# A two-layer transformer kernel: second attention scores two units in four row groups, expert biases together, last chunk in halves, idle products

## The chip, the cores and the metric

One NeuronCore of one Trainium2 chip runs the whole program. The metric is the device time of one execution in microseconds (us). Before the change it was 1590.81 us, the median of 3 runs (1589.78 to 1597.4). What the text calls a difference that can be told is 0.5%, about 8 us.

## What is computed

The input x has 16 batches of 256 tokens with 128 channels, float32. Four sub-layers follow each other, each as `x = x + layernorm(f(layernorm(x)))`:

1. a first attention (16 heads, three branches, gated),
2. a first feed-forward layer, in which each of 32 experts picks tokens by its gate,
3. a second attention with 8 heads and 2 key/value groups,
4. a second feed-forward layer: 8 experts, each token weighs two of them, and a shared expert of width 256.

The third and the fourth are the ones that the change touches most:

```python
scores = jnp.einsum('bqhrd,bkhd->bhrqk', q, k) * scale
scores = jnp.where(causal, scores, jnp.finfo(scores.dtype).min)
probs = jax.nn.softmax(scores, axis=-1)
y = jnp.einsum('bhrqk,bkhd->bqhrd', probs, v)
...
outs = jax.vmap(expert)(w1, b1, w3, b3, w2, b2)     # h @ w2e.T + b2e
y = jnp.einsum('etd,te->td', outs, gate_dense)
z = silu(xt @ ws1.T + bs1) * (xt @ ws3.T + bs3) @ ws2.T + bs2
```

## The kernel before

The program is written engine by engine (TensorE, VectorE, ScalarE, GpSimd and the DMA queue), each a stream of instructions in order, with semaphores between them. The order of the work is the order in which the Python loops write it; no scheduler moves anything.

**First feed-forward layer** (`phase_ffn0`). TensorE transposes the rows of a quarter (`turned`), scores them against the gate (`scored`), transposes the picks (`picked`) and gathers (`gathered`), four quarters in turn; between these steps it waits for VectorE and ScalarE. `keep_streaming(n)` issues n products of the identity with old data (128 by 512, two instructions each) into a bank that nobody reads. Before the change one such product stands at the start. Then come eight steps of expert products.

**Second attention** (`phase_attend1`). The work goes in 8 turns of two batches each (`Turn1`, modes second, body x6, last), then a drain. A turn has 8 units `s`. Unit s covers two "halves", each of which has its scores in one PSUM bank: `psS[:, 2 * (u % 2) + h]`, so a pair of neighbouring units fills four banks. Half `g_ = 2 * (u % 2) + h` holds its queries and keys in the 32 partitions from `32 * g_`; its products have 32 rows, so they use one of TensorE's four row groups. An even unit has groups 0 and 1, an odd one 2 and 3. Per half there are two key ranges: 32 to 128 and 256 to 160 columns wide.

Per unit the chain is: scores and mask on TensorE (`scores`), four negated row maxima on VectorE (line 2078), four exponentials with row sums on ScalarE (line 2137, `exp_ready`), the reciprocal on VectorE (2105), the scaling on GpSimd (2017, one unit later), six 128x128 transposes on TensorE (`transposes`, three units later), copies of the transposed probabilities out of PSUM (line 1990; VectorE the first half, ScalarE the second), and every second unit the values product (`values`, `psO`) with ScalarE's copy `oT` (2151). The table `PLAN` puts the projections of the next turn between: `k_0` at unit 0, `k_1` at 2, `q_0` at 3, `q_1` at 4, the output projection `y` at 5, `v` at 7. `VALUES` puts the values products at units 6, 0, 2 and 4. ScalarE copies the keys (line 2132) at the start of units 0 and 2, ahead of the exponentials of that unit; VectorE copies q, v and y after the maxima of the unit. Before the change `scores(u)` waits until the exponentials of unit u - 2 are done (`exp_ready`), whose banks it overwrites, while those of unit u - 1 may still run.

**Second feed-forward layer** (`phase_moe`). 8 chunks of 512 tokens. TensorE makes `ps1` and `ps3` of one of ten blocks (`up`), and one block later the second product (`down`, `psY`). At the end of a chunk it adds the shared expert (`hs`, two blocks, 128 rows) and all biases weighted by the gate (`wT`, 9 rows), for each of four groups of 128 tokens: hs, hs, bias. After the last chunk: the sum and its moments on VectorE, variance and power on GpSimd (2351, 2353), normalization on VectorE (2476), the addition of the residual on GpSimd (2357), and one DMA of the chunk (2325).

## Time and profile before

| what | value |
|---|---|
| median of 3 runs | 1590.81 us (1589.78 to 1597.4) |
| the profiled execution's own time | 1595.12 us |
| its span in the profile | 1593.3 us |
| mean granted TensorE clock | 0.964 |
| busy: TensorE, its weight loads | 1487.6 us (93%), 945.2 us (59%) |
| busy: VectorE, ScalarE, GpSimd | 1163.7, 1014.8, 752.5 us |
| second attention, first score to the last transposes and y | 1124.2 to about 1325 us |
| second feed-forward layer | about 1325 us to the end |

The profiled execution is 4.3 us above the median. In the rows below, PE is TensorE's products and PEld its weight loads, DVE is VectorE, ACT ScalarE, POOL GpSimd, SP the DMA queue. The end of a product is modelled, and in the second attention it lies 0.07 us behind the start of the next group, so the step of a group is read from start to start. A float32 product appears as two instructions.

### The profile page before, as it was taken

The page shows a single profiled execution, that of the slowest core. Times are in us where ns is not written, and L with a number is a line of the kernel's source. Part 1 is how long each engine was busy: PE and PEld are TensorE (multiplying, and loading weights), DVE is VectorE, ACT ScalarE, POOL GpSimd, SP SyncE. Part 2 cuts the span into 40 slices and gives each one's busy share as a digit, 9 for nine tenths or more (in the row PEclk, how much of TensorE's full clock was granted, in tenths as well). Part 3 has the DMA queues.
Part 4 walks back from the last instruction along what each step waited for, and adds up shares of the span by engine and source line. Part 5 has one row for each costly group of instructions (what it writes and reads, how often), then busy time and mean ns, then how long its engine had stood idle before and what let it go on. Part 6 is the DMA issues. An engine that isn't in the chain of part 4 may idle for free. (4 is left out here: it accounts for less than half of the span.)

```text
span 1593.3 us, 51168 instructions
## 1 busy us (share of the span) xinstructions
PE 1487.6 (93%) x18764; PEld 945.2 (59%) x18764; DVE 1163.7 (73%) x5053; ACT 1014.8 (64%) x3694; POOL 752.5 (47%) x949
## 2 busy tenths in 40 slices
PE   6689999999999999999999999675899998899997
PEld 4346566666566566665656656444677775566664
DVE  6567878788788787888788887647478874567665
ACT  2277787787778778778778778425677773233331
POOL 3646556556556655655655654206457671101001
PEclk9999999999999999999999999787699999999998
DMA  5432232233223223233223224571000000000000
GB/s 181 136 97 66 64 75 72 60 73 77 64 72 77 63 72 78 62 73 77 63 70 76 67 63 129 196 258 61 2 2 2 2 2 1 7 8 8 14 8 14
DMA packets 77930, 103.22 MB, mean 65 GB/s; under 512 B 27081, under 2 KB 35826, under 8 KB 77170
## 3 DMA queue, kind: packets, MB, share of 16 engines
q1 hardware_dynamic: 77298, 99.42, 23.1%
q8 instruction: 151, 2.47, 0.7%
q14 instruction: 97, 0.79, 0.2%
q10 hardware_dynamic: 384, 0.52, 0.1%
HBM read 34.34 MB, written 6.82 MB: 26 GB/s over the span
## 5 line engine op out<-in xcount | busy, mean ns | idle before, releaser
L1125 ACT ACTIVATE at_p<-at_p,at_nm 128x256 f32<-128x256 f32 (+7 forms) x1024 | 413.8, 406 | 148.2 <-DVE at_nm L1011 141.2
L866 POOL TENSOR_TENSOR at_p<-at_p,at_rz 128x512 f32<-128x512 f32 (+4 forms) x384 | 331.4, 863 | 304.1 <-DVE at_rz L1018 304.0
L1011 DVE CUSTOM_DVE_ANT_0 at_p<-at_psS,at_e_mask 128x256 f32<-128x256 f32 (+7 forms) x1024 | 262.1, 302 | 123.9 <-PE at_psS L1158 120.8
L1158 PE MATMUL at_psS<-at_kk,at_qT 128*32 128x512 f32 (+7 forms) x4096 | 314.3, 411 | 0.6 <-issue 0.6
L1257 PEld LDWEIGHTS at_psT<-main_ident,at_p 128*128 128x128 f32 x1536 | 168.1, 140 | 69.9 <-issue 35.6
L1257 PE MATMUL at_psT<-main_ident,at_p 128*128 128x128 f32 x1536 | 205.8, 277 | 1.8 <-POOL at_p L866 1.6
L886 POOL TENSOR_TENSOR main_spare<-at_rc,at_rsn 128x512 f32<-128x512 f32 x128 | 164.0, 1281 | 79.2 <-DVE at_rsn L931 79.0
L1125 ACT ACTIVATION_READ_ACCUMULATOR at_p<-at_p,at_nm 128x1 f32 x1024 | 192.9, 188 | 0.0
L2383 ACT ACTIVATE moe_s<-moe_ps,moe_e_b 128x512 f32<-128x512 f32 x80 | 55.0, 687 | 165.1 <-PE moe_ps L2543 165.1
L2543 PE MATMUL moe_ps<-main_xT_all,moe_e_w 128*128 128x512 f32 x320 | 152.2, 607 | 0.0
L1158 PEld LDWEIGHTS at_psS<-at_kk,at_qT 128*32 128x32 f32 x4096 | 106.6, 109 | 71.6 <-issue 46.8
L1158 PE MATMUL at_psM<-at_nqT,l_w_q 96*32 96x256 f32 x2048 | 133.2, 385 | 3.7 <-ACT main_spare L1078 3.0
L2017 POOL TENSOR_TENSOR at_p<-at_p,at_rz 128x512 f32<-128x512 f32 (+3 forms) x128 | 89.4, 726 | 65.7 <-DVE at_rz L2105 65.7
L2137 ACT ACTIVATE at_p<-at_psS,at_nm 128x32 f32<-128x32 f32 (+7 forms) x256 | 94.6, 389 | 30.3 <-DVE at_nm L2078 29.7
L1158 PEld LDWEIGHTS at_psM<-at_nqT,l_w_q 96*32 96x32 f32 x2048 | 67.8, 111 | 73.1 <-issue 36.9
L1158 PE MATMUL at_psM<-main_xT_all,at_e_w_k 128*32 128x256 f32 x1536 | 99.0, 384 | 5.3 <-POOL at_k1tok L840 5.3
L1158 PE MATMUL at_psO<-l_pT,l_val 128*32 128x256 f32 (+1 forms) x2048 | 95.0, 326 | 0.0
L2543 PEld LDWEIGHTS moe_psY<-moe_e_w,moe_hT 128*128 128x128 f32 x512 | 67.1, 195 | 37.2 <-issue 23.0
L747 DVE COPY l_pT<-at_psT 128x512 f32<-128x512 f32 x128 | 86.6, 676 | 1.1 <-PE at_psT L1257 0.8
L2543 PEld LDWEIGHTS moe_ps<-main_xT_all,moe_e_w 128*128 128x128 f32 x320 | 57.0, 195 | 48.8 <-issue 45.2
L2351 POOL TENSOR_TENSOR moe_var<-moe_mv,moe_eps 128x4 f32<-128x4 f32 x8 | 1.6, 200 | 178.0 <-DVE moe_mv L2468 178.0
L1011 DVE DVE_READ_ACCUMULATOR2_ANT at_nm<- 128x1 f32 x1024 | 84.4, 82 | 0.0
(340 smaller groups left out, 2856.4 us busy)
## 6 DMA issues: line engine op xcount, KB each, us to landing
at_qT<-main_spare SPq DMA_DIRECT2D x504, 64.0 KB, 2.0
at_kk<-main_spare SPq DMA_DIRECT2D x384, 64.0 KB, 2.0
ffn_w<-w SPq DMA_DIRECT2D x10, 1024.0 KB, 12.6
main_spare<-w SPq DMA_DIRECT2D x6, 1024.0 KB, 6.9
ks_dram<-l_pT SPq DMA_DIRECT2D x12, 256.0 KB, 4.2
at_ksb<-ks_dram SPq DMA_DIRECT2D x16, 192.0 KB, 2.7
main_resid<-x SPq DMA_DIRECT2D x8, 256.0 KB, 5.9
main_at_qk<-w_bias SPq DMA_DIRECT2D x1, 2048.0 KB, 14.4
```

The source lines that it names most:

```text
L747: return copy(pT[:, k % 2, 1024:3072].rearrange("p (b x) -> p b x", b=2)[:, :, at - 1024:at - 1024 + 256], bank.rearrange("p (b x) -> p b ...
L866: nc.gpsimd.tensor_tensor(pv, pv, rz[:, r, 0:n_].unsqueeze(2).to_broadcast([128, n_, w]), ALU.mult).then_inc(norm_ready, 1)
L886: nc.gpsimd.tensor_tensor(dst, rc[:, turn % 2, :].rearrange("p (a t) -> p a t", a=2), rsn[:, turn % 2, :].rearrange("p (a t) -> p a t", a= ...
L1011: nc.vector.tensor_tensor_reduce(p[:, s % P_RING, of_p], psS[:, s % 2, of_bank], mask[:, 256 - w:256], -1.0, FLT_MAX, ALU.add, ALU.min, nm ...
L1125: last = nc.scalar.activation(seg, seg, ACT.Exp, bias=nm[:, r, i:i + 1], scale=-1.0, accum_out=z[:, r, i:i + 1])
L1158: return nc.tensor.matmul(out, lhsT, rhs, start=start, stop=stop, skip_group_check=True)
L1257: last = nc.tensor.transpose(psT[:, u % 2, 128 * i:128 * i + 128], p[:, r, block:block + 128], ident[:])
L2017: last = nc.gpsimd.tensor_tensor(pv, pv, rz[:, r, i::2].unsqueeze(2).to_broadcast([128, 2, at.stop - at.start]), ALU.mult)
L2137: last = nc.scalar.activation(p[:, r, h, to], psS[:, 2 * (s % 2) + h, at], ACT.Exp, bias=nm[:, r, 2 * h + i:2 * h + i + 1], accum_out=z[:, ...
L2351: nc.gpsimd.tensor_tensor(var[:], mv[:, :, 1], eps[:], ALU.add).then_inc(s_var, 1)
L2383: nc.scalar.activation(s1[:, n % 2, :], ps1[:, n % 2, :], ACT.Silu, bias=b1[:, n:n + 1]).then_inc(s_silu, 1)
L2543: return nc.tensor.matmul(out, lhsT, rhs, start=start, stop=stop, skip_group_check=True)
```

## The change

Four edits.

1. `scores(first, t)` now makes two units at once, at even s: all eight products of the first passes in the order of the row groups 0, 1, 2, 3, then the masks of the one unit and of the other. It waits until the exponentials of all earlier units are done (`t.unit(first, 1)` where `t.unit(u, 2)` stood), as it overwrites all four banks. In `body`, `values` now stands ahead of the projections of the same unit. In the first turn two idle products stand at unit 1.
2. In `phase_moe` the four bias products of a chunk come first, together, and the eight of the shared expert after them.
3. The last chunk is finished by `finish`: VectorE subtracts the mean while GpSimd makes the power, then multiplies and adds the residual itself, and two DMAs carry the halves.
4. In `phase_ffn0` the idle products are three at the start instead of one, one more between `turned(q)` and `scored(q)` for q = 0, 1, 2, and one after `gathered(0)` and `gathered(2)`.

```diff
                 pe.wait_ge(g["cho"].loaded, 16 * 2)
-                keep_streaming(1)
+                keep_streaming(3)
                 for q in range(3):
                     turned(q)
+                    keep_streaming(1)
                     scored(q)
...
                     gathered(q)
+                    if q in (0, 2):
+                        keep_streaming(1)
...
-                def scores(u, t):
-                    grp = u // 2
-                    b, v = grp // 2, grp % 2
-                    if u == 0 and t.b:
+                def scores(first, t):
+
+                    if first == 0 and t.b:
                         pe.wait_ge(k_ready, 2 * t.b)
                         pe.wait_ge(q_ready, 2 * t.b)
-                    if t.unit(u, 2) > 0:
-                        pe.wait_ge(exp_ready, t.unit(u, 2))
+                    if t.unit(first, 1) > 0:
+                        pe.wait_ge(exp_ready, t.unit(first, 1))
+                    b, v = first // 4, first // 2 % 2
                     for i in (1, 0):
-                        for h, g_ in halves_of(u):
-                            rows = slice(32 * g_, 32 * g_ + 32)
-                            n_, at = (32 * (g_ + 1), 256) if i == 0 else (32 * (8 - g_), 0)
-                            mm(psS[:, 2 * (u % 2) + h, at:at + n_], q[rows, t.half, v, b, i, :], k[rows, t.half, b, v, 0:n_], i == 1, False)
+                        for u in (first, first + 1):
+                            for h, g_ in halves_of(u):
+                                rows = slice(32 * g_, 32 * g_ + 32)
+                                n_, at = (32 * (g_ + 1), 256) if i == 0 else (32 * (8 - g_), 0)
+                                mm(psS[:, 2 * (u % 2) + h, at:at + n_], q[rows, t.half, v, b, i, :], k[rows, t.half, b, v, 0:n_], i == 1, False)
+                    for u in (first, first + 1):
+                        for i in (1, 0):
...
                     for s in range(UNITS1):
-                        if t.attends:
+                        if t.attends and s % 2 == 0:
                             scores(s, t)
+                        if t.b == 0 and s == 1:
+                            for _ in range(2):
+                                mm(psO[:], ident[:], g["xT_all"][:, 0:512])
+                        if t.values_group(s):
+                            values(*t.values_group(s))
                         for n in t.tasks(s):
                             task(n, t)
-                        if t.values_group(s):
-                            values(*t.values_group(s))
...
+                def finish():
+
+                    dve.wait_ge(s_out, LAST)
+                    dve.wait_ge(s_mv, LAST + 1)
+                    for t in range(4):
+                        last = nc.vector.tensor_scalar(y[:, t, :], total[:, t, :], mv[:, t, 0:1], None, ALU.subtract)
+                    last.then_inc(s_y, 1)
+                    dve.wait_ge(s_y, LAST + 1)
+                    dve.wait_ge(s_rstd, LAST + 1)
+                    dve.wait_ge(stored, 16 * LAST)
+                    for t in range(4):
+                        last = nc.vector.scalar_tensor_tensor(out[:, t, :], y[:, t, :], rstd[:, t:t + 1], resid[:, 4 * LAST + t, :],
+                                                              ALU.mult, ALU.add)
+                        if t % 2 == 1:
+                            last.then_inc(s_out, 1)
...
                     for t in range(4):
-                        cols = slice(128 * t, 128 * t + 128)
+                        mm(psY[:, place % 3, t, :], wT[:, 128 * t:128 * t + 128], b2[:], t == 0, False)
+                    for t in range(4):
                         for n in range(SHARED1):
-                            mm(psY[:, place % 3, t, :], hs[:, n, cols], w2[:, n, :], n == 0, False)
-                        last = mm(psY[:, place % 3, t, :], wT[:, cols], b2[:], False, True)
+                            last = mm(psY[:, place % 3, t, :], hs[:, n, 128 * t:128 * t + 128], w2[:, n, :], False, n == SHARED1 - 1)
```

Two places in TensorE's stream show it. The first is the second attention, units 0 and 1 of a body turn. `at_psS` is the scores, `at_psM` the projection (here the keys), `at_psO` the values product, `at_psT` the transposes; the mask rows follow the scores. Before:

```order
L2160 MATMUL at_psS<-main_at_qk 128x256
L2160 MATMUL at_psS<-main_at_qk 128x224
L2160 MATMUL at_psS<-main_at_qk 128x32
L2160 MATMUL at_psS<-main_at_qk 128x64
L2160 MATMUL at_psS<-main_mask_b 128x32 x4
L2160 MATMUL at_psM<-main_xT_all,at_e_w_k 128x256 x2
L2160 MATMUL at_psO<-at_pT,main_at_val 32x256 x4
L2160 MATMUL at_psO<-at_pT,main_at_val 32x128 x4
L2221 MATMUL at_psT<-main_ident,at_p 128x128 x6
L2160 MATMUL at_psS<-main_at_qk 128x192
L2160 MATMUL at_psS<-main_at_qk 128x160
L2160 MATMUL at_psS<-main_at_qk 128x96
```

The same place after the change:

```order
L2163 MATMUL at_psS<-main_at_qk 128x256
L2163 MATMUL at_psS<-main_at_qk 128x224
L2163 MATMUL at_psS<-main_at_qk 128x192
L2163 MATMUL at_psS<-main_at_qk 128x160
L2163 MATMUL at_psS<-main_at_qk 128x32
L2163 MATMUL at_psS<-main_at_qk 128x64
L2163 MATMUL at_psS<-main_at_qk 128x96
L2163 MATMUL at_psS<-main_at_qk 128x128
L2163 MATMUL at_psS<-main_mask_b 128x32 x8
L2163 MATMUL at_psO<-at_pT,main_at_val 32x256 x4
L2163 MATMUL at_psO<-at_pT,main_at_val 32x128 x4
L2163 MATMUL at_psM<-main_xT_all,at_e_w_k 128x256 x2
```

The scores of the odd unit have moved ahead of the projection, the values product and the transposes of the even one, and the key projection now stands behind the values product. The streams of VectorE, ScalarE and GpSimd in this phase are the same as before.

The second is the end of a chunk in the second feed-forward layer (`moe_psY` from `moe_hT` is the experts' second product, from `moe_hs` the shared expert's, from `moe_e_b,moe_wT` the biases). Before (hs and bias go on to alternate, four times in all):

```order
L2543 MATMUL moe_ps<-main_xT_all,moe_e_w 128x512 x2
L2543 MATMUL moe_psY<-moe_e_w,moe_hT 128x128 x4
L2543 MATMUL moe_psY<-moe_e_w,moe_hs 128x128 x2
L2543 MATMUL moe_psY<-moe_e_b,moe_wT 128x128
L2543 MATMUL moe_psY<-moe_e_w,moe_hs 128x128 x2
```

After:

```order
L2572 MATMUL moe_ps<-main_xT_all,moe_e_w 128x512 x2
L2572 MATMUL moe_psY<-moe_e_w,moe_hT 128x128 x4
L2572 MATMUL moe_psY<-moe_e_b,moe_wT 128x128 x4
L2572 MATMUL moe_psY<-moe_e_w,moe_hs 128x128 x8
L2572 MATMUL moe_psY<-moe_e_w,moe_hT 128x128 x4
```

The number of products is the same; the changes between products of 9 rows and of 128 rows fall from eight to two in a chunk.

## Rows read from the trace of the kernel before

**Rows 1.** The page: busy time of TensorE, and its granted clock in 40 slices.

```profile
PE 1487.6 (93%) x18764; PEld 945.2 (59%) x18764; DVE 1163.7 (73%) x5053; ACT 1014.8 (64%) x3694; POOL 752.5 (47%) x949
...
PEclk9999999999999999999999999787699999999998
```

**Rows 2.** Windows (turns 0 and 3 of the second attention): length, busy (x) by engine, clock, DMA.

```profile
1124.19:1150.88 26.69, 24.44 (x222) 19.78 (x222) 12.24 (x47) 15.83 (x69) 11.08 (x15) 0.62 0.01 1
...
1197.46:1220.91 23.45, 22.85 (x305) 18.46 (x305) 18.47 (x73) 17.66 (x81) 16.54 (x25) 1.00 0.01 2
```

**Rows 3.** Timeline of TensorE in that turn: start, time, what, [idle before <-releaser].

```profile
1202.77 0.83 PE L2160 MATMUL at_psS<-main_at_qk 32*128 32x256 f32 x8
...
1208.79 0.83 PE L2160 MATMUL at_psS<-main_at_qk 32*128 32x256 f32 x8
...
1209.60 1.08 PE L2160 MATMUL at_psM<-main_xT_all,main_w_qk 128*32 128x128 f32 x32
1210.50 0.83 PE L2160 MATMUL at_psO<-at_pT,main_at_val 128*32 128x256 f32 x16
...
1213.07 2.02 PE L2160 MATMUL at_psM<-main_w_vo,at_oT 128*128 128x128 f32 x16 [0.18 <-ACT at_oT L2151]
1214.93 0.82 PE L2221 MATMUL at_psT<-main_ident,at_p 128*128 128x128 f32 x6
1215.68 0.84 PE L2160 MATMUL at_psS<-main_at_qk 32*128 32x256 f32 x8
...
1220.91 0.83 PE L2160 MATMUL at_psS<-main_at_qk 32*128 32x256 f32 x8
```

**Rows 4.** Timeline of all engines around unit 4 and the y projection.

```profile
1209.71 0.95 DVE L2078 TENSOR_REDUCE at_nm<-at_psS 128x1 f32<-128x32 f32 x4 [0.36 <-PE at_psS L2160]
...
1210.32 0.29 ACT L2137 ACTIVATE at_p<-at_psS,at_nm 128x32 f32<-128x32 f32 x1 [0.69 <-DVE at_nm L2078]
...
1211.67 0.21 ACT L2137 ACTIVATION_READ_ACCUMULATOR at_p<-at_psS,at_nm 128x1 f32 x1
...
1212.17 0.48 ACT L1990 COPY at_pT<-at_psT 128x384 f32<-128x384 f32 x1 [0.29 <-PE at_psT L2221]
1212.55 0.38 ACT L2151 COPY at_oT<-at_psO 128x256 f32<-128x256 f32 x1
...
1217.46 0.94 DVE L2078 TENSOR_REDUCE at_nm<-at_psS 128x1 f32<-128x32 f32 x4
```

**Rows 5.** Timeline: the key projection of unit 2 and ScalarE's copy of it.

```profile
1227.02 1.13 PE L2160 MATMUL at_psM<-main_xT_all,at_e_w_k 128*128 128x256 f32 x4
...
1228.28 0.61 ACT L2132 COPY main_at_qk<-at_psM 128x512 f32<-128x512 f32 x1
...
1228.76 0.33 ACT L2137 ACTIVATE at_p<-at_psS,at_nm 128x32 f32<-128x32 f32 x1
```

**Rows 6.** Timeline of TensorE at the end of the last chunk of experts.

```profile
1578.19 0.61 PE L2543 MATMUL moe_psY<-moe_e_w,moe_hs 128*128 128x128 f32 x4
...
1582.31 1.16 PE L2543 MATMUL moe_psY<-moe_e_w,moe_hT 128*128 128x128 f32 x8
```

**Rows 7.** Timeline of the end: normalization and the residual of the last chunk.

```profile
1587.37 1.11 DVE L2476 TENSOR_SCALAR moe_y<-moe_total,moe_mv,moe_rstd 128x128 f32<-128x128 f32 x4 [1.41 <-POOL moe_rstd L2353]
1588.56 1.26 POOL L2357 TENSOR_TENSOR moe_out<-main_resid,moe_y 128x512 f32<-128x512 f32 x1 [1.23 <-DVE moe_y L2476]
```

**Rows 8.** Windows in the second feed-forward layer, and of the first one's start.

```profile
1386.00:1566.00 180.00, 179.75 (x841) 114.54 (x840) 120.09 (x442) 62.46 (x88) 14.93 (x18) 1.00 0.02 9
...
1020.00:1040.00 20.00, 14.48 (x108) 8.19 (x104) 13.58 (x44) 7.61 (x20) 1.87 (x3) 0.52 1.03 399
```

**Rows 9.** Timeline of TensorE in the first feed-forward layer.

```profile
1014.43 1.28 PE L1740 MATMUL ffn_bank<-main_xT_all,main_ident 128*128 128x512 f32 x2 [2.58 <-PEq L2638]
1016.63 1.97 PE L1748 MATMUL ffn_bank<-main_ident,ffn_xn 128*128 128x128 f32 x8 [0.92 <-DVE ffn_xn L1566]
...
1032.74 0.69 PE L1765 MATMUL ffn_bank<-main_ident,main_spare 128*128 128x128 f32 x2 [2.05 <-DVE main_spare L1591]
```

More of the change, by code:

```diff
@@ L2202, in scores @@
                     for i in (1, 0):
-                        for h, g_ in halves_of(u):
-                            rows = slice(32 * g_, 32 * g_ + 32)
-                            n_, at = (32 * (g_ + 1), 256) if i == 0 else (32 * (8 - g_), 0)
-                            mm(psS[:, 2 * (u % 2) + h, at:at + n_], q[rows, t.half, v, b, i, :], k[rows, t.half, b, v, 0:n_], i == 1, False)
-                    for i in (1, 0):
-                        for h, g_ in halves_of(u):
-                            rows = slice(32 * g_, 32 * g_ + 32)
-                            end = 256 + 32 * (g_ + 1) if i == 0 else 32 * (8 - g_)
-                            last = mm(psS[:, 2 * (u % 2) + h, end - 32:end], mask_b[rows, 0:128], mask_b[rows, 128:160], False, True)
-                            if i == 0:
-                                last.then_inc(scores_full[g_], 1)
+                        for u in (first, first + 1):
[3 more added lines that the diff above has]
+                                mm(psS[:, 2 * (u % 2) + h, at:at + n_], q[rows, t.half, v, b, i, :], k[rows, t.half, b, v, 0:n_], i == 1, False)
@@ new lines, in scores @@
+                    for u in (first, first + 1):
+                        for i in (1, 0):
+                            for h, g_ in halves_of(u):
+                                rows = slice(32 * g_, 32 * g_ + 32)
+                                end = 256 + 32 * (g_ + 1) if i == 0 else 32 * (8 - g_)
+                                last = mm(psS[:, 2 * (u % 2) + h, end - 32:end], mask_b[rows, 0:128], mask_b[rows, 128:160], False, True)
+                                if i == 0:
+                                    last.then_inc(scores_full[g_], 1)
@@ L2324, in _ @@
                     sp.wait_ge(s_out, i + 1)
-                    sp.dma_start(io["out"][:, 4 * i:4 * i + 4, :], out[:]).then_inc(stored, 16)
-                sp.wait_ge(stored, 16 * TURNS)
+                    n_ = 4 if i < LAST else 2
+                    sp.dma_start(io["out"][:, 4 * i:4 * i + n_, :], out[:, 0:n_, :]).then_inc(stored, 16)
+                sp.wait_ge(s_out, LAST + 2)
+                sp.dma_start(io["out"][:, 4 * LAST + 2:4 * LAST + 4, :], out[:, 2:4, :]).then_inc(stored, 16)
+                sp.wait_ge(stored, 16 * (TURNS + 1))
             @block.gpsimd
@@ L2353, in _ @@
                     nc.gpsimd.tensor_tensor(rstd[:], var[:], halfneg[:], ALU.pow).then_inc(s_rstd, 1)
+                    if i == LAST:
+                        break
                     pool.wait_ge(s_y, i + 1)
@@ L2535, in _ @@
                 moments(LAST)
-                normalize(LAST)
+                finish()
             @block.tensor
```

## The prediction

> **What bounds the kernel now.** I read the page first: TensorE is busy for 93% of the span, and its clock is at the upper level (2.4 GHz) nearly everywhere; only around slices 26 to 28 is it lower [rows 1]. So the question in each stage is whether TensorE, or a chain through the other engines, ends it. Then the windows of the stages. A body turn of the second attention takes 23.45 us, 22.85 of it with a product running, against 18.47 for VectorE, 17.66 for ScalarE and 16.54 for GpSimd; turn 0 takes 26.69 at a clock of 0.62 [rows 2]. The windows of the last layer show TensorE busy for 179.75 of 180 us, VectorE for 120 [rows 8]. Both are bound by TensorE, the attention with little to spare beside it: ScalarE's 17.66 us only fit because its exponentials of one unit run while TensorE already scores the next. Last the timelines, for what a step takes.
>
> **The scores, two units at once.** Today two neighbouring units take, from pair to pair, 5.31 us (1197.46 to 1202.77), 6.02, 6.89 and 5.23 [rows 2, 3]. All four banks are overwritten at once by the new form, so a pair may start only when the exponentials of the pair before are done, and none of these can start until the pair is scored. What was an overlap becomes one chain around TensorE, VectorE and ScalarE. Its terms:
>
> - The scoring itself. One unit's scores start at 1208.79, and the next group at 1209.60 (0.81); the maxima start at 1209.71, 0.92 after the scores [rows 3, 4]. The pair's step no row shows. Its lower end is 0.81, if four row groups run beside each other as two do, the upper end 1.62, if they don't. I take 0.90, as two groups already run side by side and each group's own work stays the same, plus four more masks. One pass less of 0.7 a pair is what TensorE gains.
> - From the first maximum to the first exponential 0.61 (1209.71 to 1210.32). The four exponentials of a unit 1.56 (to 1211.67 + 0.21) [rows 4]. The release of TensorE after them about 0.19, as its next scores start at 1212.07.
> - ScalarE's copy of the transposed half 0.38 (1212.17 to 1212.55), its copy `oT` 0.38 [rows 4]. Both stand between the exponentials of the even and of the odd unit.
> - The values product 0.76 (its 0.83 less the 0.07 of overlap); q projection 0.90; y projection 1.86 (1213.07 to 1214.93); six transposes 0.75 (to 1215.68) [rows 3].
> - From the start of a key projection to ScalarE's copy 1.26 (1227.02 to 1228.28), and 0.48 more until the exponentials start [rows 5].
>
> Units 0, 1 (and the same for 2, 3): ScalarE's copy of the keys stands ahead of the exponentials, and the key projection now stands behind the values product. So pair 0.90, values 0.76, keys 1.26, copy 0.48, exponentials 1.56, copies 0.38 + 0.38, exponentials 1.56, release 0.19: 7.47. ScalarE starts an operation about 0.1 before the accumulator of the last one is read, at two places; I take 7.3. They took 5.31 and 6.02.
>
> Units 4, 5: TensorE takes its stream in order, and y stands ahead of the next pair. Pair 0.90, values 0.76, q 0.90, transposes 0.75, 0.1 to ScalarE, copies 0.76, 0.14 back, y 1.86, transposes 0.75: 6.9. They took 6.89, so nothing changes there.
>
> Units 6, 7: the maxima queue behind VectorE's work on y, and start 1.78 after the pair (1215.68 to 1217.46) [rows 3, 4]. Then 0.61, 1.56, 0.38 + 0.38, 1.56, 0.19: 6.46, with the same deduction 6.3. They took 5.23.
>
> The sum is 7.3 + 7.3 + 6.9 + 6.3 = 27.8 against 23.45: 4.35 more in a turn, **26.1 in the six body turns**. Values product and projection gain nothing from their new order: the keys are what ScalarE waits for, and they come 0.76 later. For GpSimd, the DMA queue and VectorE's stream nothing is added; their waits grow. Turn 0 has no values products, but ScalarE's function table and the lower clock [rows 2]; its two idle products lie in time in which TensorE waits for the exponentials, so they cost nothing there, and if the clock rises earlier they pay. I take +1, from -2 to +4.35 (a body turn's loss). The last turn has no keys to project; I take +1.5, from 0 to 4.35. Together **+28.6**.
>
> Here a rule weighs in. The row gives two row groups running at once in 0.81 us and says nothing on four. The Trainium skill, page "TensorE: Matmul & The Clock Gate", section "Part 3: Packing small matmuls — row/col tiling", states that four row tiles of K = 32 reach 3.07 times the rate of one, not 4. By that the pair's step would be nearer 1.1 than 0.9 us, and the sum some 6 us higher.
>
> **The biases together.** From the first product of hs to the next hT 24 instructions take 4.12 us (1578.19 to 1582.31) [rows 6]. The 16 of y, same shape and 128 rows, take 1.86, so 0.116 each [rows 3], and 24 would take 2.78. The remaining 1.34 us lies on eight changes between 9 and 128 rows, 0.17 each. Six go: 1.0 us a chunk, and as TensorE is never idle there [rows 8], 8 chunks give **-8.1**. Ends: -4, if bias products that follow each other in the same 9 rows keep half of the excess, and -10.7, if all of it goes.
>
> **The last chunk.** Now VectorE subtracts and scales (1.11) and GpSimd then adds (1.26), ending at 1589.82 [rows 7]. New: the subtraction lies beside GpSimd's power; after the power VectorE needs one pass like the 1.11, then the second half's DMA goes: at about 1588.5, **-1.3**. Ends: 0, if the pass with three operands costs double, and -1.9, if the half-sized store lands earlier too.
>
> **The idle products in the first feed-forward layer.** One product is two instructions at 1014.43 [rows 9], and this stage runs at a clock of 0.52 [rows 8], close to the lower level (1.2 GHz). The first quarter's transposes start at 1016.63; one product took 1.28 there, and two more of 1.3 to 1.7 each end at 1018.3 to 1019.1, some 2 us late. Against that stands a stretch without a gap, after which the clock should be up for transposes (1.97 us for eight now) and gathers. Later TensorE waits 2.05 us for VectorE (up to 1032.74) [rows 9], and one product fits in there. In 20 us TensorE is busy 14.48 [rows 8]; at the upper level these steps take about half, and I take it that half of them lie on the chain through VectorE and ScalarE: 3.6 us in 20, 5 over the stage, less the 2 at its start. I keep **-3**, from -6 (clock up all through) to +5 (clock stays down, and three products of 1.7 us stand in the way).
>
> **Sum**: 28.6 - 8.1 - 1.3 - 3 = +16.2. The profiled execution took 1595.1, so it would take 1611.3; the median of the runs is 4.3 lower, 1590.8, and gives **1607**. One per cent is twice the 0.5% (8 us) that a measurement of this kernel can tell.
>
> **The rivals.**
>
> *TensorE stays the bound, and the kernel gets faster.* If the chain above were hidden, a turn would lose four steps of 0.81 less 0.1 each: 2.8 us, 22.5 in 8 turns, with the rest 1556. For it: TensorE is busy 22.85 of 23.45 [rows 2]. Against it: the wait on the exponentials of the unit just before, which the rows let one follow term by term. It decides where the ring takes under 5.1 us a pair; I find 7.3. The Trainium skill, page "TensorEngine Tiling (Array Packing)", section "Theoretical Speedup", would lead here: up to four times the rate where a dimension is 32 or less. Chance 0.07.
>
> *The chain is shorter than I add it up*, by half of the loss (ScalarE's copies slip into other waits): +2.2 a turn, 13 in six, with the small terms 15, less 12.4: 1593. Chance 0.11.
>
> *Four row groups don't run beside each other.* The step is then up to 1.6, and 0.4 to 0.7 us come on top at 31 pairs: 1619 to 1628. Chance 0.09.
>
> *The clock falls in the new waits of the attention.* TensorE would wait 1.2 to 1.5 us in each pair. For it: turn 0 runs at 0.62 [rows 2]. Against it: a body turn already leaves TensorE idle for 0.6 us and waits ahead of y, at a clock of 1.00 [rows 2, 3]. A turn at the lower level would cost some 5 to 10 us more (TensorE's terms, 3 to 6 us a pair, double); half of the turns: 1630 to 1645. Chance 0.08.
>
> *The idle products don't bring the clock up*, and only delay: 1615. Chance 0.03.
>
> **How the numbers follow.** The forecast has 0.62, with a range of its own of 1599 to 1616. Faster by over 0.5% is the first rival alone, 0.07. Within 0.5% lies the second, 0.11. The rest is slower, 0.82. The range leaves out the first rival, most of the second and of the fourth: 1594 to 1628.
>
> **What would show it.** Right: a body turn of 27 to 28.5 us; the step from pair to pair about 7.3 where keys are copied and unchanged at units 4, 5; TensorE waiting for ScalarE's exponentials (line 2137) ahead of each pair; ScalarE waiting for the key projection; the pair's step at 0.9; the end of a chunk of experts 1 us shorter; the last DMA 1.3 us sooner. Wrong: turns under 23.45 us, a pair's scores that start with no wait, or a granted clock under 1 inside the attention's body turns.

## The result, and the profile after

The changed kernel takes **1623.58 us**, the median of 4 runs (1618.73 to 1625.37), against 1591.73 us for the kernel before, measured beside it (1589.78 to 1597.4, 4 runs): ratio 1.0184, 95% interval 1.0159 to 1.0210. It is slower, as forecast, inside the range (1594 to 1628), but by 31.9 us between the medians (29 us by the ratio) where 16.2 were summed; the narrower range that the forecast had for itself, 1599 to 1616, was missed. The ratios here and below are those on record; they can differ from the quotient of two medians by up to 0.002 (here 1.0200). The profiled execution took 1622.25 us, 27.1 more than the one of before, and its span grew by as much (1593.3 to 1620.4).

The page of the changed kernel, busy time of TensorE and its granted clock, which answer to [rows 1]:

```profile
PE 1481.2 (91%) x18782; PEld 929.7 (57%) x18782; DVE 1164.9 (72%) x5057; ACT 1012.7 (62%) x3694; POOL 751.6 (46%) x948
...
PEclk9889999999999999999999999796889988999999
```

TensorE has less to do, and the clock line now has eights in slices 30, 33 and 34, inside the second attention, where it had nines. (Slices 27 to 29, at the start of that layer, read 9, 6, 8 for 8, 7, 6.) Where the 27.1 us lie, by the starts and ends of TensorE's groups in both traces:

| stretch | before | after | difference | forecast |
|---|---|---|---|---|
| first attention, untouched | 1014.4 | 1016.6 | +2.2 | 0 |
| first idle product to first score | 109.8 | 106.9 | -2.9 | -3 |
| first score to the first product of the last layer | 201.4 | 239.3 | **+37.8** | +28.6 |
| last layer, to its last product | 257.9 | 249.4 | -8.4 | -8.1 |
| from there to the end | 9.9 | 8.3 | -1.6 | -1.3 |

The attention's part splits into turn 0 (26.69 to 26.36, -0.3), the six body turns (140.4 to 174.0, +33.6) and the last turn with its drain (34.4 to 38.9, +4.6). Windows of the changed kernel, turns 0, 2, 3, and the first two steps of turns 2 and 3 (answering to [rows 2]):

```profile
1123.49:1149.86 26.37, 20.90 (x228) 14.84 (x229) 11.95 (x47) 16.56 (x73) 11.93 (x16) 0.75 0.00 1
...
1178.51:1207.85 29.34, 22.70 (x305) 17.64 (x306) 18.53 (x73) 17.40 (x79) 16.84 (x25) 0.88 0.01 2
1207.85:1236.50 28.65, 21.65 (x304) 16.56 (x305) 18.53 (x73) 17.40 (x79) 16.78 (x25) 0.94 0.01 1
...
1207.85:1216.41 8.56, 5.99 (x57) 4.04 (x57) 5.12 (x22) 4.42 (x21) 3.53 (x6) 0.80 0.01 2
1216.41:1223.43 7.02, 5.49 (x89) 4.02 (x90) 3.67 (x13) 4.52 (x21) 6.34 (x10) 1.00 0.00 0
1178.51:1185.50 6.99, 4.42 (x57) 3.18 (x57) 5.12 (x22) 4.42 (x21) 3.52 (x6) 0.93 0.00 1
1185.50:1194.77 9.27, 8.09 (x88) 5.95 (x89) 3.67 (x13) 4.51 (x21) 7.11 (x11) 0.68 0.01 2
```

ScalarE and VectorE are busy as long in a turn as before, TensorE a little less in spite of the fall; all the added time is idle. Each body turn has steps of 7.0, 7.0, 6.9 and 6.2 us, but in each the clock falls once, to its lower level (1.2 GHz), in the first or in the second step: 8.6 us for 7.0 in turns 1, 3 and 5, and 9.27 in turns 2, 4 and 6. Without the fall the turn would be 7.00 + 7.02 + 6.88 + 6.19 = 27.1 us.

The first step of turn 2, which the fall does not yet touch, shows the chain term by term; timeline of all engines:

```profile
1178.50 0.81 PE L2163 MATMUL at_psS<-main_at_qk 32*128 32x256 f32 x16 [1.28 <-ACT at_p L2140]
...
1179.29 0.86 PE L2163 MATMUL at_psO<-at_pT,main_at_val 128*32 128x256 f32 x16
...
1180.08 1.13 PE L2163 MATMUL at_psM<-main_xT_all,at_e_w_k 128*128 128x256 f32 x4
...
1181.30 0.59 ACT L2135 COPY main_at_qk<-at_psM 128x512 f32<-128x512 f32 x1 [2.57 <-PE at_psM L2163]
...
1181.78 0.29 ACT L2140 ACTIVATE at_p<-at_psS,at_nm 128x32 f32<-128x32 f32 x1
...
1183.21 0.50 ACT L1993 COPY at_pT<-at_psT 128x384 f32<-128x384 f32 x1
...
1183.84 0.39 ACT L2140 ACTIVATE at_p<-at_psS,at_nm 128x96 f32<-128x96 f32 x1
...
1185.27 0.55 ACT L1993 COPY at_pT<-at_psT 128x384 f32<-128x384 f32 x1
```

The pair's step is 0.79 (to the values product; 0.81 in the middle of many), values 0.79, keys to ScalarE's copy 1.22, copy 0.48, exponentials 1.43, two copies 0.63, exponentials 1.43, release 0.23 to the next scores at 1185.50: 7.00. The copy of the keys ends ScalarE's wait of 2.57 us, and the exponentials (line 2140 now) end TensorE's of 1.28. The same step a turn later, TensorE with the clock down:

```profile
1207.84 0.90 PE L2163 MATMUL at_psS<-main_at_qk 32*128 32x256 f32 x16 [1.28 <-ACT at_p L2140]
...
1208.73 1.51 PE L2163 MATMUL at_psO<-at_pT,main_at_val 128*32 128x256 f32 x16
...
1210.17 1.95 PE L2163 MATMUL at_psM<-main_xT_all,at_e_w_k 128*128 128x256 f32 x4
```

Values and keys take 1.51 and 1.95 us instead of 0.86 and 1.13, and both stand in the chain, so the fall is paid in full. TensorE by groups over the six body turns, first of the changed kernel, then of the kernel before (count, busy, mean ns, idle before it):

```profile
L2226 PE MATMUL at_psT<-main_ident,at_p 128*128 128x128 f32 x288 | 45.7, 288 | 13.2 <-ACT at_pT L1993 8.6 <-DVE at_pT L1993 4.6
...
L2163 PE MATMUL at_psS<-main_at_qk 32*128 32x256 f32 (+7 forms) x384 | 22.3, 345 | 21.6 <-ACT at_p L2140 21.6
```

```profile
L2221 PE MATMUL at_psT<-main_ident,at_p 128*128 128x128 f32 x289 | 42.5, 280 | 2.4 <-DVE at_pT L1990 2.1
L2160 PE MATMUL at_psS<-main_at_qk 32*128 32x256 f32 (+7 forms) x385 | 39.3, 318 | 0.0
```

The scores cost TensorE 17 us less and bring 21.6 us of waiting for the exponentials that was not there; the transposes wait 10.8 us more. Ahead of the pair of units 6 and 7 there is no such wait: y stands there, as before.

The end of the last chunk on TensorE, and the end of the program, of the changed kernel (answering to [rows 6, 7]):

```profile
1608.13 1.15 PE L2572 MATMUL moe_psY<-moe_e_b,moe_wT 9*128 9x128 f32 x8
1609.22 2.05 PE L2572 MATMUL moe_psY<-moe_e_w,moe_hs 128*128 128x128 f32 x16
1611.11 1.06 PE L2572 MATMUL moe_psY<-moe_e_w,moe_hT 128*128 128x128 f32 x8
```

```profile
1614.76 0.87 DVE L2498 TENSOR_SCALAR moe_y<-moe_total,moe_mv 128x128 f32<-128x128 f32 x4
1615.01 1.11 POOL L2364 TENSOR_TENSOR moe_rstd<-moe_var,moe_halfneg 128x4 f32<-128x4 f32 x1
1616.20 1.14 DVE L2504 SCALAR_TENSOR_TENSOR moe_out<-moe_y,moe_rstd,main_resid 128x128 f32<-128x128 f32 x4 [0.57 <-DVE moe_y L2498]
1616.84 0.33 SPq L2334 DMA_DIRECT2D out<-moe_out  x1
1617.37 0.33 SPq L2336 DMA_DIRECT2D out<-moe_out  x1
```

The 24 instructions of biases and shared expert take 2.98 us (1608.13 to 1611.11) instead of 4.12; the subtraction lies beside GpSimd's power, and the pass with three operands costs 1.14, no more than the old one's 1.11.

### The profile page after: what moved, and what is told of

The parts are those of the page before. It is cut to its first block and busy times, and to the rows that moved or that the text cites. A ratio compares the mean times of both kernels' runs of the same rounds, so it can differ in the third digit from the quotient of the medians.

```text
span 1620.4 us, 51208 instructions
## 1 busy us (share of the span) xinstructions
PE 1481.2 (91%) x18782; PEld 929.7 (57%) x18782; DVE 1164.9 (72%) x5057; ACT 1012.7 (62%) x3694; POOL 751.6 (46%) x948
## 5 line engine op out<-in xcount | busy, mean ns | idle before, releaser
L2081 DVE TENSOR_REDUCE at_nm<-at_psS 128x1 f32<-128x32 f32 (+7 forms) x256 | 60.2, 298 | 39.6 <-PE at_psS L2163 39.6
## 6 DMA issues: line engine op xcount, KB each, us to landing
ffn_w<-w SPq DMA_DIRECT2D x10, 1024.0 KB, 12.3
```

The lines of the kernel that those rows point to most:

```text
L2081: nc.vector.tensor_reduce(nm[:, s % RING1, 2 * h + i:2 * h + i + 1], psS[:, 2 * (s % 2) + h, at], AX.X, ALU.max, negate=True).then_inc(max ...
```

## The experiments

After the result two accounts stood against each other. Mine: a ring through scores, keys, exponentials (the place of the pair and of the key projection in TensorE's stream), plus the clock that falls in its waits. The rival: the joint wait on four banks, or four row groups at once, is what costs. Runs of one group were made on one chip and share their runs of the kernel before. Ratios are to these, with 95% intervals; "clean" is a step or turn without a fall of the clock.

| kernel | median us | ratio | body turn, mean (us) |
|---|---|---|---|
| all_but_scores | 1585.83 | 0.9927 (0.9902 to 0.9953) | 23.5 |
| scores_only | 1628.90 | 1.0209 (1.0180 to 1.0237) | 28.3 |
| keys_first | 1588.99 | 0.9957 (0.9940 to 0.9974) | 24.2 |
| filled | 1607.84 | 1.0074 (1.0051 to 1.0097) | 27.1 |
| split | 1616.01 | 1.0133 (1.0099 to 1.0167) | 28.6 |
| values_last | 1616.72 | 1.0134 (1.0098 to 1.0170) | 28.7 |
| front_only | 1595.98 | 1.0006 (0.9989 to 1.0024) | 23.4 |
| all_but_scores_products | 1581.89 | 0.9917 (0.9888 to 0.9947) | 23.4 |
| filled_two | 1607.72 | 1.0071 (1.0047 to 1.0094) | 27.1 |
| filled_values_last | 1603.11 | 1.0046 (1.0029 to 1.0063) | 26.3 |
| biases_and_finish | 1582.17 | 0.9911 (0.9889 to 0.9932) | 23.4 |

The kernel before had a median of 1595.83 us beside the first four, 1594.7 beside the next four, 1595.05 beside the last three; the changed kernel's own body turn is 29.0 us in the mean, the one of before 23.4.

### Which part of the change costs: all_but_scores, scores_only

The first is the changed kernel with the attention's `scores` and `body` of before (and so without the first turn's idle products); the second the kernel before with the pairs alone.

```diff
# all_but_scores, from the changed kernel
-                        if t.attends and s % 2 == 0:
+                        if t.attends:
                             scores(s, t)
...
# scores(u, t), its wait and the order of tasks and values also as before the change
# scores_only, from the kernel before: scores(first, t) as in the change, and
-                        if t.attends:
+                        if t.attends and s % 2 == 0:
                             scores(s, t)
```

> The changed kernel with the second attention as it was before (scores of one unit, wait two units back, projections ahead of values, no idle products there); the other three edits stay. Theory (the loss is all in the attention's new chain): the attention is back at 204.8 us from its first score to the first expert product, and the three other edits keep what the two profiles show for them, 2.9 at the first feed-forward layer, 8.6 at the experts, 1.6 at the end: 13 us under the kernel before, ratio 0.992. Rival (part of the loss comes from the other edits or from a drift of the whole program): at or above the kernel before.

> The kernel before with the paired scores and their wait alone; values stay behind the projections, no idle products, nothing else. Theory (chain through the exponentials): body turns of 26 to 28 us against 23.45, TensorE waiting for the exponentials ahead of each pair, the attention 28 to 38 us longer, 1618 to 1630 in all. If the order of values and keys were what costs (rival), the attention would stay within 10 us of the kernel before.

The sign is decided: 0.9927 without the pairs, 1.0209 with nothing but them. Both times came as expected. In all_but_scores the attention from its first score to the first product of an expert took 202.3 us, where 204.8 were expected; 2.2 of the difference lie in turn 0, whose clock was 0.68 instead of 0.62. In scores_only the attention is 32.5 us longer than before. The values product stands last there, and its steps at units 0 to 3 came at 6.2 to 8.7 us, with a fall of the clock in every body turn; the turns took 26.8 to 30.4, where 26 to 28 were expected.

### The place of the key projection: keys_first

```diff
# from the changed kernel; q, y and v stay behind the values product
                     for s in range(UNITS1):
+                        early = [n for n in t.tasks(s) if n[0] == "k"]
+                        for n in early:
+                            task(n, t)
                         if t.attends and s % 2 == 0:
                             scores(s, t)
...
                         for n in t.tasks(s):
-                            task(n, t)
+                            if n not in early:
+                                task(n, t)
```

> The changed kernel with the key projections (k_0, k_1) issued ahead of the pair of scores of the same unit, so that they run while TensorE waits for the exponentials, and ScalarE finds them ready. Theory (keys and their copy lie in the chain at units 0 to 3): those two pairs fall from 7.0 to about 5.6 us, a body turn by about 3, and as the waits get short the clock stays up, which is another 11 us over the stage: 25 to 35 us under the changed kernel, near 1592. Rival (the wait on the exponentials alone makes the pair's step): the pairs fall by under 0.5 us each.

Nothing else is changed, the joint wait included, and the body turn falls to 24.3 us (23.5 in turn 1), the median by 35 us, the upper end of what was expected. A window of keys_first (turn 3), and TensorE and ScalarE in its first step:

```profile
1197.05:1221.35 24.30, 19.70 (x304) 15.51 (x305) 18.47 (x73) 17.50 (x79) 16.79 (x25) 1.00 0.01 2
```

```profile
1200.98 1.03 PE L2163 MATMUL at_psM<-main_xT_all,at_e_w_k 128*128 128x256 f32 x4
1203.06 0.83 PE L2163 MATMUL at_psS<-main_at_qk 32*128 32x256 f32 x16 [1.05 <-ACT at_p L2140]
```

```profile
1197.09 0.67 ACT L2135 COPY main_at_qk<-at_psM 128x512 f32<-128x512 f32 x1
1198.62 0.29 ACT L2140 ACTIVATE at_p<-at_psS,at_nm 128x32 f32<-128x32 f32 x1 [0.86 <-DVE at_nm L2081]
```

The key projection now lies in TensorE's wait, ScalarE copies the keys while the pair is scored, and its exponentials wait for the maxima alone: steps of 6.02 and 5.22 instead of 7.0 and 7.0, which is the 5.6 us of the expectation in the mean only. The clock stayed at its upper level in all six body turns. So with the same joint wait the loss of a body turn is 0.9 us instead of 3.7 plus the falls: the place of the keys is three quarters of the ring's cost. The last 0.9 us are the difference of four steps (6.0, 5.2, 6.9, 6.2 against 5.3, 6.0, 6.9, 5.2 before), most of it at units 6 and 7, whose late maxima are now in the chain.

### The joint wait: split

```diff
# the changed kernel with scores(u, t) of before, whose wait is t.unit(u, 2)
                         if t.attends and s % 2 == 0:
                             scores(s, t)
+                            scores(s + 1, t)
```

> The changed kernel, but the two units of a pair are scored as before the change, each in two row groups and each behind its own wait (unit u waits for the exponentials of unit u - 2); both still stand together at the even unit, so that values products, projections and key projection stay behind the second one. The body turn of the changed kernel is 27.07 us where the clock doesn't fall (7.00, 7.00, 6.88, 6.19). Theory (the place in TensorE's stream makes the ring): the second unit's scores still wait for the last exponentials, and the keys' copy still comes behind them, so the pair steps stay within 0.3 us of 7.0, 7.0, 6.9 and 6.2, a turn without a fall of the clock 26.5 to 27.5 us, the whole 1608 to 1628 us. Rival (the common wait, or the common use of the four banks, is what costs): the turn falls to 23.5 to 25 us, and the whole to 1585 to 1600.

TensorE's timeline in the first step of its turn 3:

```profile
1209.76 0.83 PE L2163 MATMUL at_psS<-main_at_qk 32*128 32x256 f32 x8
1210.41 0.22 PE L2163 MATMUL at_psS<-main_mask_b 32*128 32x32 bf16 x4
1211.01 0.78 PE L2163 MATMUL at_psS<-main_at_qk 32*128 32x192 f32 x8 [0.38 <-ACT at_p L2140]
...
1211.77 0.86 PE L2163 MATMUL at_psO<-at_pT,main_at_val 128*32 128x256 f32 x16
1212.55 1.13 PE L2163 MATMUL at_psM<-main_xT_all,at_e_w_k 128*128 128x256 f32 x4
```

The first unit is scored before the last exponentials are done, and the second waits for them. The first step is 6.97, as with the joint wait. The second has a fall of the clock in every turn (8.1 to 9.5 us), so no turn was clean, 28.0 to 29.1 us in all, and my limit for clean turns (26.5 to 27.5) could not be read. The third and the fourth step, at a clock of 1.00, took 8.1 and 4.85, from first unit to first unit: each misses the 0.3 us that I allowed, while their sum, 12.9, is within 0.2 of the changed kernel's 13.07. An estimate of a clean turn from this: 6.97 and 12.94 as they are, and for the second step the 8.5 of turn 3 less the 1.6 us that a fall of this kind cost in the changed kernel, 26.8 in all. The rival's 23.5 to 25 is out: neither the joint wait nor four groups at once is what costs the most, but what stands behind the second unit in TensorE's stream.

### Values product ahead or behind: values_last

```diff
# from the changed kernel
-                        if t.values_group(s):
-                            values(*t.values_group(s))
                         for n in t.tasks(s):
                             task(n, t)
+                        if t.values_group(s):
+                            values(*t.values_group(s))
```

> The changed kernel with the values product behind the projections again, as before the change. Theory: the values product's 0.77 us goes out of the way of the key projection, so the two steps of units 0 to 3 fall from 7.00 to about 6.2 each where the clock doesn't fall, those of units 4 to 7 stay at 6.88 and 6.19: a turn without a fall of the clock 25.5 us (the kernel with the paired scores alone showed 6.21 and 6.23 in such turns). The clock still falls once or more in most turns and takes a part back, 1.5 to 3 us in a turn; so in all 4 to 10 us faster than the changed kernel's ratio, 1610 to 1620. Rival (the order of values and keys is indifferent, as the wait on the exponentials ends last): the steps stay at 7.0 and the time at 1620 to 1626.

Turn 1 was clean, turn 2 not; windows of values_last:

```profile
1152.78:1178.32 25.54, 20.10 (x305) 15.56 (x305) 16.46 (x62) 17.45 (x79) 11.74 (x18) 1.00 0.01 3
...
1178.32:1208.67 30.35, 24.23 (x305) 18.08 (x305) 18.72 (x74) 17.76 (x79) 16.69 (x25) 0.83 0.01 2
```

Where a step is clean, the values product's 0.77 us does leave the chain of units 2 and 3 (6.23 for 7.0), and in turn 1 that of units 0 and 1 too (6.22); the time is inside the expected 1610 to 1620. The ratio (1.0134) is below the change's 1.0184, but their intervals overlap; in the profile falls cost back nearly all of it, up to 4 us in a turn. The expectation took 25.5 us, turn 1's, for every clean turn, which filled_values_last, below, shows to be wrong.

### The clock: filled, filled_two, filled_values_last

```diff
# filled, from the changed kernel: ahead of each pair from turn 1
                         if t.attends and s % 2 == 0:
+                            idle(s, t)
                             scores(s, t)
+                def idle(s, t):
+                    if t.b:
+                        pe.wait_ge(o_ready, 4 * t.b - 3 + s // 2)
+                        mm(psO[:], ident[:], g["xT_all"][:, 0:512])
# filled_two, from filled
-                    if t.b:
+                    if t.b and s < 4:
# filled_values_last, from filled: the edit of values_last
```

> The changed kernel with one idle product (two instructions, 0.86 us at the upper level) ahead of each pair of scores from turn 1 on, in the time in which TensorE waits for the exponentials; nothing else moves. Theory (the falls of the clock in the body turns, to the lower level, cost 1.57 to 2.27 us a turn beside the chain): no fall in the body turns, every body turn at 27.07 us, the attention 11 us shorter. Rival (the chain alone; the clock does not matter): no change, or longer by what the products delay.

> The changed kernel with an idle product ahead of the pairs of units 0 and 2 alone (from turn 1), where TensorE waits longest; the kernel with one ahead of all four had a turn of 27.13 us with no fall of the clock, 0.87 of it the idle product ahead of units 4 and 5, which stood in TensorE's way, and gave 0.82 back at units 6 and 7. Theory (the falls come from the waits of those two steps): the clock stays at the upper level and the turn takes 27.0 to 27.2 us, the whole 1.005 to 1.010 of the kernel before, 1603 to 1611. Rival (each wait of the turn counts, those ahead of units 4 to 7 and of y too): falls come back in most turns, the turn takes 27.8 to 29 us, the whole 1612 to 1620.

> The changed kernel with an idle product ahead of each pair (from turn 1) and with the values product behind the projections. Theory: the chain without falls of the clock is 25.5 us where the values product stands last, plus nearly nothing for the idle products, as those ahead of all four pairs changed the turn by 0.06 us: turns of 25.3 to 25.8 us with no fall, which is 1.6 us less than the 27.13 of the filled kernel in six turns, 10 us in all: 1.000 to 1.003 of the kernel before, 1595 to 1601. Rival (with the shorter chain the idle products stand in the way, or the clock falls all the same): turns of 26.5 us and more, 1603 to 1610.

An idle product computes nothing that is used. Put into TensorE's waits, it takes the falls away. In filled all six body turns are 27.12 to 27.14 us, as expected; the attention is 15.7 us shorter than the change's, where 11 were expected, as turn 0 and the last turn came out shorter too. A window of filled (turn 3), windows of two body turns of filled_two, and TensorE's timeline where the idle product stands between the transposes and the pair:

```profile
1205.78:1232.90 27.12, 23.39 (x312) 16.79 (x313) 18.43 (x73) 17.40 (x79) 16.62 (x25) 1.00 0.01 2
```

```profile
1175.12:1202.23 27.11, 21.81 (x308) 16.25 (x309) 18.61 (x74) 17.44 (x79) 16.64 (x25) 1.00 0.01 2
1202.23:1229.34 27.11, 21.81 (x308) 16.25 (x309) 18.53 (x73) 17.44 (x79) 16.80 (x25) 1.00 0.01 2
```

```profile
1207.88 1.02 PE L2163 MATMUL at_psO<-main_xT_all,main_ident 128*128 128x512 f32 x2
1209.23 0.83 PE L2163 MATMUL at_psS<-main_at_qk 32*128 32x256 f32 x16 [0.33 <-ACT at_p L2140]
```

All six body turns of filled_two are 27.1 us at the upper level too, which is the change's turn put together from its clean steps. The kernel does more work and is 1.1% faster than the change (1.0071 against 1.0184). Two products in a turn do as much as four, so it is enough to fill the waits ahead of units 0 and 2; whether filling the others alone would do, no run shows. Over all profiles, the clock fell in 23 of the 24 body turns of the four kernels with the keys behind the pair and unfilled waits (the change, scores_only, split, values_last), and in none of the 18 of the three filled ones.

filled_values_last missed its expectation: 1.0046 instead of 1.000 to 1.003, with turns of 26.4 us where I had 25.3 to 25.8. No fall was in them. A window of its turn 3, and its VectorE and ScalarE in the first step of it, show why:

```profile
1201.02:1227.44 26.42, 23.41 (x312) 16.66 (x313) 18.50 (x73) 17.50 (x79) 16.64 (x25) 1.00 0.01 2
```

```profile
1204.24 0.56 DVE L1993 COPY at_pT<-at_psT 128x384 f32<-128x384 f32 x1 [1.11 <-PE at_psT L2232]
...
1204.71 0.86 DVE L2068 BATCH_NORM_STATS2 at_stats_r<-main_resid 128x6 f32<-128x128 f32 x4
...
1205.61 0.38 DVE L2072 BATCH_NORM_AGGREGATE at_mv_r<-at_stats_r 128x2 f32<-128x6 f32 x4
...
1205.91 0.92 DVE L2081 TENSOR_REDUCE at_nm<-at_psS 128x1 f32<-128x96 f32 x4
...
1206.49 0.34 ACT L2140 ACTIVATE at_p<-at_psS,at_nm 128x96 f32<-128x96 f32 x1 [0.78 <-DVE at_nm L2081]
```

From turn 2 on VectorE makes the moments of a finished batch between the copy and the odd unit's maxima, and ScalarE waits 0.78 us for these. Turn 1 has no such batch yet: its first step is 6.21, those of all later turns 7.08 to 7.15. With the values product last, that step is bound by VectorE, and the order is worth 0.7 us a turn, not 1.5.

### The small parts: front_only, all_but_scores_products, biases_and_finish

```diff
# front_only: the kernel before, with edit 4 of the change alone
# all_but_scores_products: all_but_scores, and in body, ahead of the tasks
+                        if t.b == 0 and s == 1:
+                            for _ in range(2):
+                                mm(psO[:], ident[:], g["xT_all"][:, 0:512])
# biases_and_finish: all_but_scores without edit 4
```

> The kernel before with only the idle products in the first feed-forward layer. Forecast of the prediction: -3 us (from -6 to +5), 1588 to 1593 where the kernel before has 1592 to 1596. In the profiles so far this stage, from its first product to the first scores of the attention, took 109.8 and 107.5 us without the idle products, and 106.9, 105.6, 108.9 and 110.3 with them: a mean of 108.6 and of 107.9. Rival: what the products gain in clock they lose in delay, and the ratio is 0.999 to 1.001.

> The attention of the kernel before, with all other parts of the change, and with the two idle products of the first turn (they stand between the scores of units 1 and 2 of turn 0). Without them this kernel measured 1585.8 us, ratio 0.993, and its first turn took 27.9 us at the lower clock for most of it, where a body turn takes 23.45. If the idle products keep TensorE busy in turn 0 and the clock rises earlier, turn 0 takes 25 to 27 us and the whole 1583 to 1585 (ratio 0.990 to 0.993). If they only stand in the way of turn 0's scores, since without the pairs TensorE has less time to spare there, turn 0 takes 28 to 29 us and the whole 1586 to 1588.

> The kernel before with the biases together and the last chunk in halves, without any idle product. By the profiles the stage of the experts is 8.5 to 10.2 us shorter wherever the biases are together, and the end 1.5 to 1.6 us shorter wherever it is in halves. Theory (these two carry all of the gain, the idle products of the first layer nothing): ratio 0.992 to 0.995, 1582 to 1587. Rival (the idle products give some us that the run with them alone did not show): ratio 0.996 to 0.998.

The idle products of the first feed-forward layer are worth nothing that these runs show: front_only has a ratio of 1.0006, its rival's, and the forecast's 1588 to 1593 was missed. From the first one to the first score the ten profiles with them took 105.6 to 110.5 us, mean 108.8, the three without 107.5 to 109.8, mean 108.4. The clock is not theirs alone; here is the window that answers to the second of [rows 8], in front_only and then, without any idle product added, in biases_and_finish:

```profile
1023.74:1043.74 20.00, 15.62 (x122) 7.86 (x121) 14.44 (x47) 8.82 (x25) 1.88 (x3) 0.81 1.03 399
```

```profile
1020.04:1040.04 20.00, 11.60 (x105) 6.47 (x102) 14.32 (x47) 8.31 (x23) 1.87 (x3) 0.74 1.04 399
```

0.81 with them, 0.74 without, and 0.52 in the one profile that the forecast rested on, whose code in this layer is that of biases_and_finish: much of that low clock was no property of the code. Nor do they delay: the first product that takes VectorE's picks starts 12.2 us after the stage's first in all ten profiles with them, and 13.2, 12.7 and 12.2 us in the three without.

In turn 0 the two products seem to help: 22.52 us in all_but_scores_products at a clock of 0.79, against 26.69, 24.47, 23.85 and 23.80 in four profiles with unpaired scores without them. The second of these, 24.47, is all_but_scores, for which the expectation gives 27.9, a figure that its trace does not bear out; and 22.52 is below the 25 to 27 expected, so part of the difference may be the clock of turn 0, which differs among the other four too (0.62 to 0.71). But the ratios, 0.9917 and 0.9927, cannot tell the two kernels apart. biases_and_finish has no idle product beyond the one of before, and is as fast, 0.9911, just beyond the expected 0.992 to 0.995: 14 us faster than the kernel before by this ratio (12.9 between the medians) and the simplest of the three. The profiles account for 10.9 of that: 9.4 in the last layer (257.2 in the mean of three without the edit, 247.8 of ten with it) and 1.5 at the end; the interval begins at 10.8.

## Why the prediction was right, and where it was off

- **Sign and cause**: right for the ring. The pair can't start before the exponentials of the pair before, and the turn is a ring; the joint place of the scores ahead of values and keys makes it (keys_first, split). Of the signs that the prediction named, most came: TensorE waits for the exponentials, though ahead of three of the four pairs only; ScalarE waits 2.57 us for the key projection; units 4 and 5 are unchanged. But a granted clock under 1 in the body turns (0.88 to 0.94) was one of its signs of being wrong, and the turns as measured, 28.7 to 29.3, lie above its 27 to 28.5.
- **Size of the attention's term**: this was off, +37.8 against +28.6, and the mis-sized term is the clock. I priced a body turn at the upper level and gave "the clock falls in the new waits" 0.08, half of the turns at 5 to 10 us each. It fell in all six, but for 1.6 or 2.3 us each time. The six turns cost +33.6; with the waits filled (filled_two) +22.3; so the falls are 11.3. In the last turn and drain +4.6 became 1.7 (filled, clock 1.00) or 2.7 (filled_two, clock 0.95), so 2 to 3 more. My argument against it, that a body turn already leaves TensorE idle at a clock of 1.00, set 0.6 us of idle time in a turn before against what became 6.6 to 7.0.
- **What was luck**: without the falls the attention costs about 24 us (turn 0 -0.3, and as in filled 22.4 for the six turns and 1.7 for the last), some 5 less than forecast, and the falls added 13 to 14. The first error hid a part of the second. With the two of them the time ended inside 1594 to 1628, but in the 1619 to 1628 that the prediction gave to row groups that don't run beside each other, which is not what happened.
- **The chain itself**: 27.1 for the forecast 27.8. The pair's step was 0.79 to 0.81, the lower end, not 0.90 (0.1 at four places); exponentials and copies 1.43 and 0.63, not 1.56 and 0.76, which the deduction of 0.17 covered only in part. Steps: 7.0, 7.0, 6.9, 6.2, forecast 7.3, 7.3, 6.9, 6.3. The unchanged third step and the late maxima of the fourth came as read.
- **Turn 0 and the last turn**: -0.3 for +1, in its range, and 4.6 for +1.5, just above its range (0 to 4.35); with the clock up (filled) 1.7.
- **Biases**: right within the range. -1.14 us a chunk (4.12 to 2.98), so 0.19 for each of the six changes saved where I had 0.17, if it is the changes that cost (no run varied them alone); the layer gave 8.4 in the first pair of profiles and 9.4 in the mean, for 8.1.
- **Last chunk**: -1.6 for -1.3 by the first pair of profiles; the pass with three operands costs as much as one with two.
- **Idle products in the first layer**: -3 forecast, -2.9 in the first pair of profiles, and 0 by the runs (1.0006, 0.9989 to 1.0024). The agreement was chance: the stage differs by up to 5 us from one profile to the next.
- **The rivals**: "four row groups don't run beside each other" fell by the step of 0.81. The rate that the Trainium skill gives for four row tiles (page "TensorE: Matmul & The Clock Gate", section "Part 3: Packing small matmuls — row/col tiling") would have made it nearer 1.1, by the prediction's estimate; the trace does not show that loss here. "TensorE stays the bound" fell by the 21.6 us of waiting for the exponentials.

What stays open: which property of a wait brings the clock down. keys_first has waits of 0.99 to 1.13 and of 0.93 us ahead of two of its pairs (from turn 2 on) and kept the clock, filled_two has one of 1.19 ahead of units 4 and 5 and kept it too, the change has 1.28 and 1.19 in a row and lost it. No run varied the length of one wait alone.

## What to carry to other kernels

Merging two steps of an engine's stream saves its time and moves what stood between them behind the second one; ask which other engine waits for that. Here two key projections a turn, 1.0 us each from start to start, cost 2.8 us a turn more behind the pair than ahead of it, falls of the clock not counted. Where a change makes the busiest engine wait, price the waits once more with a fallen clock on the part of the chain that this engine holds, and try an idle product in the longest wait before judging the change. And take out the parts one by one: under a slowdown of 1.8% lay a gain of 0.9%.

## What the runs showed of the hardware

- Eight products of 32 rows in four row groups, with different widths (32 to 256 columns), take 0.79 to 0.81 us from start to start with their masks, as much as four in two groups.
- A kernel can do more on TensorE and be faster: 24 idle instructions over six turns (12.3 us busy, 594 ns each in the trace) brought 1.1%.
- The clock also differs between profiles of the same code: the same 20 us of the first feed-forward layer (from 5.6 us after its first product) had 0.52 and 0.74 without added products. One profile is not enough to price a low clock.
- In a ring through several engines a fall of TensorE's clock costs what TensorE's part of the ring costs at the lower level: values and keys went from 0.86 and 1.13 us to 1.51 and 1.95, and the step from 7.0 to 8.6.
